# Bf16 copies of the rounded FFN numbers in an early-fusion transformer layer, with new engine orders and a new load plan

## The chip, the cores and the metric

The kernel runs on one core of a Trainium2 chip (trn2). The metric is device time in microseconds (us) for one launch, with all loads and stores in it; a single profiled execution on the chip gives the trace. Engines are named as the profile names them: PE (TensorE, with its weight loads as PEld), DVE (VectorE), ACT (ScalarE), POOL (GpSimd), SP (SyncE, which issues DMAs).

## The reference

Sixteen images of 96x96 are cut into 36 patches each; with a class token and 77 text rows every image has T = 114 rows of width 256. All numbers are float32 in and out.

```python
h = tok(x, W, b, cls, pos, gamma, beta)            # patch embedding and layernorm
h = concatenate([h, txt], axis=1)                  # 37 + 77 = 114 rows
h = h + attn(layernorm(h))                         # 16 heads of 16, causal, latent 128 wide
h = h + ffn(layernorm(h))
# ffn: bitlinear = act_quant(x) @ weight_quant(w).T
#   act_quant:    round(x * 127 / max|x|) clipped, per row
#   weight_quant: round(w / mean|w|) clipped to -1, 0, 1, times the mean
gate = silu(bitlinear(x, w_gate)); up = bitlinear(x, w_up)     # 256 -> 1024
out  = bitlinear(gate * up, w_down)                            # 1024 -> 256
```

## The kernel before, in words

Images go in pairs (i = 0 to 7, x = 0 or 1 in the pair). Each engine has its own program, an order of work written out by hand as a list of calls of small helpers; semaphores tie the lists together, and each engine takes its list strictly in order. Pairs 0 and 1 are a written-out start, `Fori(2, 7)` is a loop with five turns (pairs 2 to 6), and the last pair and what is left over are a written-out end. A turn of the loop holds the attention of pair i and the FFN of the pair or two before it, woven together.

Loads: SP issues the embedding weights (w_emb), the patches, `rows`, the attention weights, the three 1 MB FFN weights (L317) and the text; ACT issues the identity, the first texts and constants. The bias rows for tiles of three images (`rows3`) are loaded by SP as three copies of 37 rows (L344), and DVE adds them up in `ready_bias3` (L751). PE starts with warm-up products on a zero tile (L1153), then `embed` (L1168, L1170) makes tokens: two tiles of an image pair, then four tiles of three images. Tokens of the four late tiles go through `tokn` and are placed in `h` by SP's `place_tokens` (L324, L325); `ln1_stat` (L794) of pair 2 waits until all of the first two late tiles are placed.

Attention of one image: `scores` (L1281, L1271, L1289) into four PSUM banks, `row_max` on DVE (L814, two halves), `split_max` on POOL (L400, L402), `transpose_max` (L1308) and `evac_max` on ACT (L568), `scores_T` (L1298) and `add_max` (L1314), `exp` on ACT (L574), `values` (L1324), `transpose_y` (L1332).

FFN of one image: `centre`, `input_max`, `input_round` on DVE, `transpose_fx` (L1338), `evac_fxT` on ACT (L592), then in halves of 512 columns `gate` (L1347) into the bank G_ps, `tanh` on ACT (L599), the gate product on DVE (L875), `up` (L1355) into the bank U_ps, the up product on DVE (L881). Then `hidden_max` (L887) and small scale steps on DVE, `quant` on ACT (L604: hid times a scale plus a magic number of 1.5 * 2^23, which rounds; written as float32 in `hq`), `transpose_hid` on PE (L1363: eight float32 turnings of 128 columns, four into G_ps and four into U_ps), `evac_hT` on ACT (L609: takes the magic number off and writes bf16), `down` (L1371) and `ffn_out` on DVE (L909), stored by SP (L330). `transpose_hid` in its two halves is tied to both banks that `gate` and `up` use.

The FFN weights are made ternary in the start: `sum_abs` on ACT (gate, up; L614) and DVE (down; L914), `sum_weights` on PE (L1211), `weight_scales` on DVE (L918 to L924), `round_weights` on ACT (L618) and `ternary` on DVE (L929, L931). Before, `sum_weights` stands on PE's list behind the values of image 0, and `weight_scales` on DVE's behind the row maxima of image 1.

## Time and profile before

| | us |
|---|---|
| three runs, median | 251.65 |
| three runs, lowest | 251.33 |
| the profiled execution, its time | 251.18 |
| the profiled execution, its span in the trace | 249.3 |

The third run took 680.68 us. PE is busy for 217.3 us of the span (87%), DVE 175.8 (71%), ACT 143.0 (57%), POOL 67.7 (27%). All times of rows are us from the start of the span. PE's busy time is taken from modelled ends, so that a PE that is always busy may still have slack inside. In a row of the timeline, start and duration come first, then engine, line, operation, result<-operands, count, and in brackets the engine's idle time just before it with what ended it.

### The profile page before, as it was taken

The numbers are of one execution on the slowest core, as the hardware profiler recorded it, in microseconds if no ns is written. First come the engines' busy times: TensorE is split into PE (matmuls) and PEld (weight loads), VectorE is DVE, ScalarE is ACT, GpSimd is POOL, SyncE is SP. The second block draws the span as 40 slices with busy tenths as digits, with TensorE's granted clock in tenths as the row PEclk, the third lists the DMA queues.
The fourth block names the chain that finished last, engine by engine and source line by source line (L and its number), as shares of the span: only waits on it lengthen the run. The fifth ranks groups of instructions, "written<-read, shape, count | busy, mean of one in ns | idle before, by whom it ended". The sixth has DMA issues, their size and how long they took to land.

```text
span 249.3 us, 7371 instructions
## 1 busy us (share of the span) xinstructions
PE 217.3 (87%) x2772; PEld 156.0 (63%) x2772; DVE 175.8 (71%) x411; ACT 143.0 (57%) x209; POOL 67.7 (27%) x208
## 2 busy tenths in 40 slices
PE   7678289897789999999999999999999988947773
PEld 2457167775567587668757876776678566524562
DVE  0162037819979878887888798788878897984940
ACT  2035207477447577576758576766667585564341
POOL 5030002305841153033404231531144054213000
PEclk9999859999999999999999999999999999995955
DMA  6996750000000001000000000010000000000101
GB/s 210 310 395 213 205 159 14 20 21 0 4 22 18 3 12 32 0 0 19 19 0 0 26 11 0 0 37 0 0 19 19 0 3 3 21 20 0 39 0 39
DMA packets 8847, 11.92 MB, mean 48 GB/s; under 512 B 1407, under 2 KB 6815, under 8 KB 8829
## 3 DMA queue, kind: packets, MB, share of 16 engines
...
q10 hardware_dynamic: 758, 0.42, 0.6%
...
## 4 chain that ended last, share of the span: by engine, by line
PE 58%; ACT 10%; SPq 8%; DVE 8%; issue 6%; DMA 6%; POOL 3%; DVEq 0%; POOLq 0%; ACTq 0%
PE GU_ps L1363 6%; PE M L1324 5%; DMA rows<-tok_rows 5%; PE GU_ps L1371 5%; PE S_ps L1289 5%; SPq L344 4%; PE GU_ps L1355 4%; PE GU_ps L1347 4%; PE M L1235 4%; PE S_ps L1298 4%; ACT hT L609 3%; PE GU_ps L1168 3%; ACT hq L604 3%; PE M L1253 3%; DVE nmax L814 3%
## 5 line engine op out<-in xcount | busy, mean ns | idle before, releaser
L814 DVE TENSOR_REDUCE nmax<-S_ps 114x8 f32<-114x912 f32 x32 | 33.9, 1100 | 1.4 <-PE S_ps L1289 1.2
L574 ACT ACTIVATE prob<-S_ps 114x912 f32<-114x912 f32 x32 | 28.9, 928 | 9.3 <-PE S_ps L1314 9.3
L400 POOL TENSOR_TENSOR nmax_p<-nmax,ones 114x16 bf16<-114x16 f32 x16 | 4.2, 264 | 84.0 <-DVE nmax L814 84.0
L599 ACT ACTIVATE th<-GU_ps,xs 114x512 f32<-114x512 f32 x29 | 19.9, 687 | 10.4 <-PE GU_ps L1347 9.4
L881 DVE TENSOR_TENSOR hid<-ga,GU_ps 114x512 f32<-114x512 f32 x29 | 19.7, 681 | 5.1 <-PE GU_ps L1355 4.8
L1168 PE MATMUL GU_ps<-w_emb,pat 128*111 128x256 f32 (+1 forms) x60 | 16.4, 431 | 7.8 <-DVE rows L751 4.5
L875 DVE SCALAR_TENSOR_TENSOR ga<-th,GU_ps 114x512 f32<-114x512 f32 x29 | 19.4, 670 | 3.0 <-ACT th L599 2.8
L1363 PE MATMUL GU_ps<-ident,hq 114*128 114x114 f32 x120 | 16.2, 279 | 4.2 <-ACT hq L604 3.9
L1324 PE MATMUL M<-prob,vone 114*32 114x114 f32 x512 | 18.5, 266 | 1.4 <-ACT prob L574 1.1
L887 DVE TENSOR_REDUCE hs<-hid 114x1 f32<-114x1024 f32 x16 | 19.3, 1208 | 0.3
L604 ACT ACTIVATE hq<-hid,hs 114x1024 f32<-114x1024 f32 x16 | 18.4, 1152 | 1.2 <-DVE hs L901 1.2
L1168 PEld LDWEIGHTS GU_ps<-w_emb,pat 128*111 128x111 f32 (+1 forms) x60 | 11.7, 200 | 11.8 <-issue 6.9
L1355 PE MATMUL GU_ps<-wu,fxT 128*114 128x512 bf16 x58 | 18.0, 392 | 1.0 <-DVE hid L881 0.8
L581 ACT COPY yT<-M 128x456 f32<-128x456 f32 x16 | 8.6, 538 | 17.7 <-PE M L1324 17.6
L1347 PE MATMUL GU_ps<-wg,fxT 128*114 128x512 bf16 x58 | 17.9, 390 | 0.8 <-ACT fxT L592 0.7
L609 ACT ACTIVATE hT<-GU_ps 128x912 bf16<-128x912 f32 x15 | 14.0, 933 | 6.8 <-PE GU_ps L1363 6.8
L1363 PEld LDWEIGHTS GU_ps<-ident,hq 114*128 114x128 f32 x120 | 12.6, 147 | 7.9 <-issue 7.0
L568 ACT COPY maxT<-M 128x456 bf16<-128x456 bf16 x16 | 8.6, 535 | 15.5 <-PE M L1308 15.4
L1324 PEld LDWEIGHTS M<-prob,vone 114*32 114x32 f32 x512 | 11.4, 109 | 9.1 <-issue 8.0
L1298 PE MATMUL S_ps<-qT,kT 32*114 32x114 f32 x512 | 17.1, 269 | 0.0
L1289 PE MATMUL S_ps<-kT,qT 32*114 32x228 f32 x256 | 16.3, 367 | 0.8 <-ACT kT L554 0.8
L1298 PEld LDWEIGHTS S_ps<-qT,kT 32*114 32x114 f32 x512 | 14.2, 174 | 3.5 <-issue 2.7
(163 smaller groups left out, 464.0 us busy)
## 6 DMA issues: line engine op xcount, KB each, us to landing
...
wg_f<-w_gateT SPq DMA_DIRECT2D x1, 1024.0 KB, 11.9
wu_f<-w_upT SPq DMA_DIRECT2D x1, 1024.0 KB, 13.9
wd_f<-w_downT SPq DMA_DIRECT2D x1, 1024.0 KB, 12.6
...
```

Of the source, the lines that this page charges most:

```text
L574: act.activation(prob[0:T, 2 * n:2 * n + 2].rearrange("p g c t -> p g (c t)"), S_ps[0:T, 2 * n:2 * n + 2, 0:4 * T], ACT.Exp).then_inc(s_pr ...
L599: act.activation(th[0:T, x, n], bank[0:T], ACT.Tanh, scale=xs[0:T, x, 2:3]).then_inc(s_th, 1)
L604: act.activation(hq[0:T, x], hid[0:T, x], ACT.Copy, scale=hs[0:T, x, 4:5], bias=MAGIC).then_inc(s_hq, 1)
L609: act.activation(hT[:, x].rearrange("p (b k) t -> p b (k t)", b=2), banks[:, :, 0:IK // 2 * T], ACT.Copy, bias=-MAGIC).then_inc(s_hT, 1)
L814: dve.tensor_reduce(nmax[0:T, x, p * 2 * HPB:(p + 1) * 2 * HPB].rearrange("p (j c) -> p j c", j=2), S_ps[0:T, p * 2:p * 2 + 2, 0:HPB * T]. ...
L1168: pe.matmul(EMB_PS[t][0:r], tile[:, k], w_emb[:, k], start=k == 0, stop=False)
L1289: mm = pe.matmul(S_ps[0:T, j, f * 2 * T:(f + 1) * 2 * T], qT[row(j), f, x * T:(x + 1) * T], kT[row(j), :, f, x * T:(x + 1) * T], start=Fal ...
L1298: mm = pe.matmul(S_ps[0:T, j, c * T:(c + 1) * T], kT[row(j), c % 2, c // 2, x * T:(x + 1) * T], qT[row(j), c // 2, x * T:(x + 1) * T], sta ...
L1324: mm = pe.matmul(YT_ps[at:at + COL, hd // HPB], vone[0:T, x, hd], prob[0:T, hd % 8 // 2, hd // 8 * 2 + hd % 2], start=True, stop=True)
L1347: mm = pe.matmul(bank[0:T], fxT[:, x, k], wg[:, k, n * HALF:(n + 1) * HALF], start=k == 0, stop=k == EK - 1)
L1355: mm = pe.matmul(bank[0:T], fxT[:, x, k], wu[:, k, n * HALF:(n + 1) * HALF], start=k == 0, stop=k == EK - 1)
L1363: mm = pe.transpose(banks[:, half, k * T:(k + 1) * T], hq[0:T, x, at * P:(at + 1) * P], ident[0:T, 0:T])
```

## The change

The rounded numbers get one more pass on ACT: `halve` takes the magic number off `hq` and writes whole numbers of at most 127 as bf16 (`hq_h`). `transpose_hid` turns these: eight bf16 turnings into one bank (U_ps, seen as bf16), one semaphore step in place of two; `evac_hT` is then a plain copy of 912 bf16 columns. G_ps is no longer touched by it.

The lists of PE, DVE, ACT and POOL are written anew. In the loop, PE has `transpose_hid` of an image in one piece behind `up`, the input turnings (`transpose_fx`) come ahead of the hidden turning of the second image, and `gate` and `up` (.., 1, 0) move to the end of the turn before. In the start, `sum_weights` comes ahead of the scores of image 0, and DVE has `sum_abs` of the down weights and `weight_scales` ahead of the first `row_max`; late tiles of the embedding alternate between U_ps and G_ps. In the end, the input turnings and gates of pair 7 come ahead of the hidden turnings of pair 6.

Loads: w_emb in three parts with a semaphore each, waited for part by part; the patches of pair 0, `rows` and the bias rows go from SP's queue to ACT's, the bias rows as 36 + 1 rows instead of 37; the text as 64 + 13 rows instead of 77. Pair 2's first normalisation waits only for its own two images' tokens. There are 8 warm-up products instead of 11.

```diff
+TEXT_FULL = 64
+EMB_PARTS = 3
...
         hT = sb("hT", [P, 2, IK, T], BF16)
...
+        EMB_PS = (M1[:, 0:E], U_ps[:, 0:E], G_ps[:, 0:E], U_ps[:, 0:E], G_ps[:, 0:E], U_ps[:, 0:E])
         WSUM_PS = G_ps[:, 0:3]
...
+        N_TOK = 2 * 32, (BATCH - 2 * WHOLE - 2) * 32
...
                 for m, n in enumerate(tile_images(t)):
+                    landed = ld_tok[0 if n // 2 == WHOLE else 1]
                     sp.dma_start(h[0:NPATCH, n], tokn[m * IMG:m * IMG + NPATCH, t]).then_inc(landed, 16)
                     sp.dma_start(h[NPATCH:IMG, n], tokn[m * IMG + NPATCH:(m + 1) * IMG, t]).then_inc(landed, 16)
...
-            sp.dma_start(w_emb[:], tok_w.rearrange("(k p) e -> p k e", p=P)).then_inc(ld_emb, 16)
-            load_patches(0, ld_pat[0])
-            sp.dma_start(rows[0:FULL], tok_rows[0:FULL]).then_inc(ld_row, 16)
-            sp.dma_start(rows[FULL:ROWS], tok_rows[FULL:ROWS]).then_inc(ld_row, 16)
+            for m in range(EMB_PARTS):
+                k = slice(m * PK // EMB_PARTS, (m + 1) * PK // EMB_PARTS)
+                sp.dma_start(w_emb[:, k], tok_w.rearrange("(k p) e -> p k e", p=P)[:, k]).then_inc(ld_emb[m], 16)
...
-            for m in range(GROUP):
-                sp.dma_start(rows3[m * IMG:(m + 1) * IMG], tok_rows[0:IMG, 0:2]).then_inc(ld_row3, 16)
-            sp.dma_start(rows[ROWS:TRIPLE, 2:4], tok_rows[0:TRIPLE - ROWS, 2:4]).then_inc(ld_row3, 16)
             load_ffn(2, wd_f, w_downT, IK)
-            sp.dma_start(h[IMG:T, 4:BATCH], txt[4:BATCH].rearrange("n t e -> t n e")).then_inc(ld_txt, 16)
+            for a, b in ((0, TEXT_FULL), (TEXT_FULL, TXT)):
+                sp.dma_start(h[IMG + a:IMG + b, 4:BATCH], txt[4:BATCH, a:b].rearrange("n t e -> t n e")).then_inc(ld_txt, 16)
...
+            act.dma_start(pat[:, 0], patches[0]).then_inc(ld_pat[0], 16)
+            act.dma_start(rows[0:FULL], tok_rows[0:FULL]).then_inc(ld_row, 16)
+            act.dma_start(rows[FULL:ROWS], tok_rows[FULL:ROWS]).then_inc(ld_row, 16)
             act.dma_start(ident[:], identity).then_inc(ld_ident, 16)
             act.dma_start(h[IMG:T, 0:2], txt[0:2].rearrange("n t e -> t n e")).then_inc(ld_txt_first, 16)
...
+            for m in range(GROUP):
+                for a, b in ((0, NPATCH), (NPATCH, IMG)):
+                    act.dma_start(rows3[m * IMG + a:m * IMG + b], tok_rows[a:b, 0:2]).then_inc(ld_row3, 16)
+            act.dma_start(rows[ROWS:TRIPLE, 2:4], tok_rows[0:TRIPLE - ROWS, 2:4]).then_inc(ld_row3, 16)
...
-            def evac_hT(i, x, banks=GU_ps):
+            def halve(i, x):
                 n = i * 2 + x
-                act.wait_ge(s_hT_ps, n * 2 + 2)
-                act.activation(hT[:, x].rearrange("p (b k) t -> p b (k t)", b=2), banks[:, :, 0:IK // 2 * T], ACT.Copy,
-                               bias=-MAGIC).then_inc(s_hT, 1)
+                act.wait_ge(s_hq, n + 1)
+                act.activation(hq_h[0:T, x], hq[0:T, x], ACT.Copy, bias=-MAGIC).then_inc(s_hq_h, 1)
+
+            def evac_hT(i, x, bank=U_ps):
+                act.wait_ge(s_hT_ps, i * 2 + x + 1)
+                act.copy(hT[:, x].rearrange("p k t -> p (k t)"), bank.bitcast(BF16)[:, 0:IK * T]).then_inc(s_hT, 1)
...
-            evac_const()
+            sum_abs(1, wu_f, wu)
             evac_k(0)
             gather_patches(3)
+            evac_v(0)
             evac_max(0, 0)
             exp(0, 0, 0)
-            evac_v(0)
             exp(0, 0, 1)
-            gather_patches(4)
-            sum_abs(1, wu_f, wu)
...
             with act.Fori(2, PAIRS - 1) as i:
+                evac_max(i - 1, 1)
                 evac_xnT(i)
-                evac_fxT(i - 2, 0)
-                tanh(i - 2, 0, 0)
-                evac_max(i - 1, 1)
                 exp(i - 1, 1, 0)
                 tanh(i - 2, 0, 1)
                 exp(i - 1, 1, 1)
+                evac_lat(i)
                 evac_q(i)
-                evac_lat(i)
                 evac_fxT(i - 2, 1)
                 evac_k(i)
                 tanh(i - 2, 1, 0)
+                quant(i - 2, 0)
                 evac_yT(i - 1, 1)
                 tanh(i - 2, 1, 1)
+                halve(i - 2, 0)
                 evac_v(i)
-                quant(i - 2, 0)
                 evac_max(i, 0)
+                evac_hT(i - 2, 0)
                 exp(i, 0, 0)
                 exp(i, 0, 1)
-                evac_hT(i - 2, 0)
                 quant(i - 2, 1)
+                halve(i - 2, 1)
                 evac_yT(i, 0)
+                evac_fxT(i - 1, 0)
                 evac_hT(i - 2, 1)
-            evac_fxT(5, 0)
+                tanh(i - 1, 0, 0)
...
             quant(7, 0)
+            halve(7, 0)
             evac_hT(7, 0)
             quant(7, 1)
-            evac_hT(7, 1, S_ps[:, 0:2])
+            halve(7, 1)
+            evac_hT(7, 1, S_ps[:, 0])
...
             embed_norm(0)
             ln1_stat(0, 0)
             ln1_stat(0, 1)
+            ready_bias3()
             ln1_aggr(0)
+            ready_copies()
...
             embed_centre(1)
             embed_norm(1)
             ln1_stat(1, 0)
-            ready_bias3()
+            sum_abs(2, wd_f)
+            ln1_stat(1, 1)
+            weight_scales()
             row_max(0, 0, 0)
             row_max(0, 0, 1)
-            embed_stat(2)
-            ln1_stat(1, 1)
-            embed_aggr(2)
...
             embed_norm(3)
+            ternary(0, wg_f, wg)
+            ln2_stat(0, 0)
+            ln2_aggr(0, 0)
+            ternary(1, wu_f, wu)
...
-                for _ in range(11):
+                for _ in range(8):
...
-                if t == 0:
-                    pe.wait_ge(ld_emb, N_EMB)
                 tile = pat[:, t] if t < WHOLE else pat3[:, t - WHOLE]
                 for k in range(PK):
+                    if t == 0 and k * EMB_PARTS % PK == 0:
+                        pe.wait_ge(ld_emb[k * EMB_PARTS // PK], N_EMB)
                     pe.matmul(EMB_PS[t][0:r], tile[:, k], w_emb[:, k], start=k == 0, stop=False)
...
-            def transpose_hid(i, x, half, banks=GU_ps):
-                pe.wait_ge(s_hq, i * 2 + x + 1)
-                for k in range(IK // 2):
-                    at = half * IK // 2 + k
-                    mm = pe.transpose(banks[:, half, k * T:(k + 1) * T], hq[0:T, x, at * P:(at + 1) * P], ident[0:T, 0:T])
+            def transpose_hid(i, x, bank=U_ps):
+                pe.wait_ge(s_hq_h, i * 2 + x + 1)
+                for k in range(IK):
+                    mm = pe.transpose(bank.bitcast(BF16)[:, k * T:(k + 1) * T], hq_h[0:T, x, k * P:(k + 1) * P], ident_h[0:T, 0:T])
                 mm.then_inc(s_hT_ps, 1)
...
             project_k(0)
+            pe.wait_ge(keff_sb, 1)
+            sum_weights()
             scores(0, 0)
-            pe.wait_ge(dkvT_sb, 1)
+            pe.wait_ge(wscale, 1)
             embed(2)
+            pe.wait_ge(s_v, 1)
             transpose_max(0, 0)
             scores_T(0, 0)
             add_max(0, 0)
-            project_v(0)
-            pe.wait_ge(s_embn, 3)
+            values(0, 0, 0)
+            scores(0, 1)
+            values(0, 0, 1)
+            pe.wait_ge(dkvT_sb, 1)
             embed(3)
-            scores(0, 1)
-            pe.wait_ge(s_v, 1)
-            values(0, 0, 0)
-            values(0, 0, 1)
-            pe.wait_ge(keff_sb, 1)
-            sum_weights()
             pe.wait_ge(s_yT, 1)
...
             with pe.Fori(2, PAIRS - 1) as i:
-                pe.wait_ge(s_fxT, i * 2 - 2)
-                gate(i - 2, 1, 0)
                 scores(i, 0)
-                pe.wait_ge(s_hid, i * 4 - 6)
-                up(i - 2, 1, 0)
...
+                pe.wait_ge(s_hid, i * 4 - 4)
+                transpose_hid(i - 2, 0)
                 add_max(i, 0)
-                pe.wait_ge(s_ga, i * 4 - 4)
-                transpose_hid(i - 2, 0, 0)
-                pe.wait_ge(s_hid, i * 4 - 4)
-                transpose_hid(i - 2, 0, 1)
                 pe.wait_ge(s_k, i * 2 + 2)
                 transpose_y(i - 1, 1)
+                pe.wait_ge(s_hT, i * 2 - 3)
+                down(i - 2, 0)
                 values(i, 0, 0)
                 scores(i, 1)
-                pe.wait_ge(s_hT, i * 2 - 3)
-                down(i - 2, 0)
                 values(i, 0, 1)
-                transpose_hid(i - 2, 1, 0)
+                pe.wait_ge(s_ga, i * 4 - 4)
+                transpose_fx(i - 1, 0)
                 pe.wait_ge(s_res, i * 2 - 3)
-                transpose_hid(i - 2, 1, 1)
-                pe.wait_ge(s_yT, i * 2 + 1)
-                transpose_xn(i + 1)
+                transpose_hid(i - 2, 1)
                 pe.wait_ge(s_y, i * 2)
                 transpose_y(i, 0)
-                pe.wait_ge(s_hT, i * 2 - 2)
-                transpose_fx(i - 1, 0)
-                down(i - 2, 1)
                 pe.wait_ge(s_fxT, i * 2 - 1)
                 gate(i - 1, 0, 0)
-                pe.wait_ge(s_xnT, i + 2)
+                scores_T(i, 1)
                 transpose_max(i, 1)
-                scores_T(i, 1)
+                pe.wait_ge(s_hT, i * 2 - 2)
+                down(i - 2, 1)
+                pe.wait_ge(s_nmT, i * 2 + 2)
+                transpose_xn(i + 1)
                 add_max(i, 1)
+                pe.wait_ge(s_ga, i * 4 - 3)
+                gate(i - 1, 0, 1)
...
             pe.wait_ge(s_ga, 28)
-            transpose_hid(6, 0, 0)
-            pe.wait_ge(s_hid, 28)
-            transpose_hid(6, 0, 1)
-            pe.wait_ge(s_y, 15)
-            transpose_y(7, 1)
-            pe.wait_ge(s_hT, 13)
-            transpose_hid(6, 1, 0)
-            transpose_hid(6, 1, 1)
-            pe.wait_ge(s_hT, 14)
             transpose_fx(7, 0)
             pe.wait_ge(s_prob, 32)
             gate(7, 0, 0, S_ps[:, 0])
             gate(7, 0, 1, S_ps[:, 2])
+            pe.wait_ge(s_hid, 28)
+            transpose_hid(6, 0)
+            pe.wait_ge(s_hT, 13)
+            down(6, 0)
             up(7, 0, 0, S_ps[:, 1])
+            up(7, 0, 1, S_ps[:, 3])
             transpose_fx(7, 1)
...
-            pe.wait_ge(s_ga, 31)
-            transpose_hid(7, 0, 0)
             pe.wait_ge(s_hid, 31)
-            transpose_hid(7, 0, 1)
+            transpose_hid(7, 0)
             pe.wait_ge(s_hid, 32)
             down(7, 0, M1)
-            transpose_hid(7, 1, 0, S_ps[:, 0:2])
-            transpose_hid(7, 1, 1, S_ps[:, 0:2])
+            pe.wait_ge(s_ga, 29)
+            transpose_hid(7, 1, S_ps[:, 0])
+            pe.wait_ge(s_ga, 30)
             down(7, 1, S_ps[:, 2])
```

## Rows read from the trace of the kernel before

**Rows 1.** The chain that ended last: start, duration, engine, tile, line, count
```profile
81.02 0.86 PE S_ps L1289 x16
...
196.43 0.97 PE S_ps L1289 x16
```
**Rows 2.** Busy time by stretch: length, busy per engine, granted clock, DMA share, GB/s
```profile
12.50:27.50 15.00, 12.17 (x85) 9.13 (x85) 5.77 (x16) 7.74 (x13) 2.40 (x6) 1.00 0.82 292
...
27.50:31.80 4.30, 0.00 (x0) 0.01 (x1) 0.55 (x2) 0.00 (x0) 0.00 (x0) 0.77 0.55 163
31.80:37.00 5.20, 5.18 (x13) 3.88 (x14) 1.91 (x2) 0.00 (x0) 0.53 (x2) 0.53 0.59 186
...
56.00:73.20 17.20, 13.36 (x229) 9.68 (x222) 15.31 (x34) 9.60 (x12) 10.01 (x18) 1.00 0.04 9
...
142.40:165.50 23.10, 22.51 (x336) 16.35 (x336) 19.41 (x47) 15.85 (x25) 6.93 (x22) 1.00 0.03 10
```
**Rows 3.** Timeline of the start, all engines
```profile
6.80 11.09 SPq L344 DMA_DIRECT2D rows<-tok_rows  x3
...
21.04 0.40 SPq L317 DMA_DIRECT2D wd_f<-w_downT  x1
...
26.33 1.04 PE L1289 MATMUL S_ps<-kT,qT 32*114 32x228 f32 x16 [0.84 <-ACT kT L554]
31.25 0.42 DVE L751 TENSOR_TENSOR rows<-rows 111x256 f32<-111x256 f32 x1 [10.62 <-DMA rows<-tok_rows]
31.59 2.12 DVE L814 TENSOR_REDUCE nmax<-S_ps 114x8 f32<-114x912 f32 x2
...
31.82 5.21 PE L1168 MATMUL GU_ps<-w_emb,pat 128*111 128x256 f32 x12 [4.45 <-DVE rows L751]
...
39.95 2.28 DVE L914 TENSOR_REDUCE w_abs<-wd_f 128x1 f32<-128x2048 f32 x1
39.96 2.75 PE L1168 MATMUL GU_ps<-w_emb,pat 128*111 128x256 f32 x12
...
55.12 0.43 DVE L794 BATCH_NORM_STATS2 a_st<-h 114x6 f32<-114x256 f32 x1 [6.05 <-DMA h<-tokn]
```
**Rows 4.** DMA issues on the page: queue, count, size, us from issue to landing
```profile
wu_f<-w_upT SPq DMA_DIRECT2D x1, 1024.0 KB, 13.9
wd_f<-w_downT SPq DMA_DIRECT2D x1, 1024.0 KB, 12.6
```
**Rows 5.** Timeline of one turn of the loop
```profile
154.65 1.15 ACT L604 ACTIVATE hq<-hid,hs 114x1024 f32<-114x1024 f32 x1
...
155.26 0.37 PE L1308 MATMUL M<-ident_h,nmax_p 114*128 114x114 bf16 x4
...
155.47 0.60 PE L1355 MATMUL GU_ps<-wu,fxT 128*114 128x512 bf16 x2
...
158.43 0.94 ACT L609 ACTIVATE hT<-GU_ps 128x912 bf16<-128x912 f32 x1
...
161.46 1.00 PE L1363 MATMUL GU_ps<-ident,hq 114*128 114x114 f32 x8
...
162.29 0.58 PE L1217 MATMUL M<-ident,xn 114*128 114x114 f32 x4
```
**Rows 6.** Timeline of the end
```profile
224.24 1.62 PE L1363 MATMUL GU_ps<-ident,hq 114*128 114x114 f32 x8 [2.17 <-ACT hq L604]
...
226.88 0.64 PE L1338 MATMUL GU_ps<-ident,fq 114*128 114x114 f32 x2 [1.02 <-ACT hT L609]
...
228.06 1.93 PE L1347 MATMUL S_ps<-wg,fxT 128*114 128x512 bf16 x4 [0.54 <-ACT fxT L592]
...
239.81 1.14 ACT L604 ACTIVATE hq<-hid,hs 114x1024 f32<-114x1024 f32 x1
...
241.78 1.73 PE L1363 MATMUL S_ps<-ident,hq 114*128 114x114 f32 x8
...
246.52 0.48 DVE L909 SCALAR_TENSOR_TENSOR res<-S_ps,hs,h 114x256 f32<-114x256 f32 x1 [4.01 <-PE S_ps L1371]
```

474 lines of the change are left out of this document (241 added, 233 removed).

## The prediction

> **What bounds the kernel now.** I read the chain that ended last first, to cut the span into stages. The second score products of the loop's first pair start at 81.02, those of the last pair at 196.43 [rows 1]: the start takes 81 us, five turns of the loop take 115.41 us, 23.08 each, and the end takes 249.3 - 196.43 = 52.9 us. Then the busy time by stretch, to see what limits each stage. In a turn PE is busy 22.51 of 23.10 us, DVE 19.41, ACT 15.85, all at the full clock [rows 2]: the loop is bound by PE's list, and only 0.59 us of a turn is a wait that PE shows. Third, the timeline of the start: PE does nothing at all from 27.5 to 31.8, works at half speed from 31.8 to 37 (granted clock 0.53, the lower of its two levels, 1.2 GHz), and from 56 to 73.2 is busy for only 13.36 of 17.20 us [rows 2]. Last the end, where the chain passes from engine to engine and PE waits. So there are three places to gain: start and end by waits, the loop only by less PE work.
>
> **The start.** Step 1: scores of image 0 are there at 26.33 + 1.04 = 27.37, but the first row maximum starts at 31.59, because the bias rows stand ahead of it on DVE and these land only at 31.25; SP needed 11.09 us to issue three copies of 37 rows, and the issue of wd_f waited behind them until 21.04 [rows 3]. After the change these copies stand on ACT's queue with 36 + 1 rows, and what comes last is another thing: DVE does sum_abs of wd_f (2.28 us, [rows 3]) and the scales ahead of the first row maximum, and PE has sum_weights ahead of the scores. So the question is when wd_f lands. Before: 21.04 + 12.6 = 33.6 [rows 3, 4]. wu_f, issued at 4.8, landed 13.9 later [rows 4], about 18.7; behind it now stand three patch loads of 303 KB and wd_f with 1024 KB, 1.93 MB, at the 292 GB/s of the stretch 12.5 to 27.5 [rows 2] 6.6 us: an estimate of 25 if nothing of it moved earlier, and 18.7 at best. I take 24. Then 24 + 2.28, and about 0.7 for five tiny scale operations and 1.3 for scores that could not begin before sum_weights: the row maximum starts at 28.3, 3.3 us earlier. Bounds: 4.2 earlier if wd_f is no issue (27.4, the scores' end), and if wd_f lands at 33.6 as before, 33.6 + 2.28 + 0.7 = 36.6, 5.0 later.
>
> The Trainium skill has two rules on this. "DMA: Bandwidth & Descriptors", section "Issuing engines are not separate DMA queues", says that queues of several engines share the same sixteen DMA engines and that a second issuer saves only issue time: by this alone wd_f would come no earlier, which is the first rival below. The same page, under "Why a DMA increments its semaphore by 16 and not by 1", says that a copy runs on the largest number up to 16 that divides its outer size, so 37 rows run on one engine and 36 on twelve. The 11.09 us for three issues [rows 3] agree with the second; no run here has yet shown the first.
>
> Step 2: the next embedding tile takes 5.21 us at the low clock and 2.75 at the full one [rows 3], after PE's idle 4.3 us. With an idle time of about half that, I take 2.0 of the 2.46 us; bounds 0 and 2.46. Step 3: DVE sits for 6.05 us until tokens are placed [rows 3], with work of pair 0 and 1 behind it; PE pays for it from 56 to 73.2 with 17.20 - 13.36 = 3.84 us idle. Now DVE makes gate and up weights ternary while tokens are placed, and waits for pair 2's tokens only. I take 2.5 of the 3.84; bounds +1 (loss, since rounding on ACT now stands ahead of ternary, which can hold DVE) and -3.84. Issues on ACT: ten more at some 0.40 us each (that of wd_f, [rows 3]) are 4 us of ACT's time in front of its first copy. That copy waits for a PE product whose loads land later than that, so I count 0; without that cover, up to 4 us once. Three warm-up products fewer fall into a wait for loads: 0.
> Start: -3.3 - 2.0 - 2.5 = -7.8 us, between +6 and -10.5.
>
> **The loop.** Turning: eight float32 columns blocks take PE from 161.46 to 162.29, 0.83 us from the start of one group to that of the next; four bf16 turnings (of the maxima) take it from 155.26 to 155.47, 0.21 [rows 5]. So eight cost 0.42, a gain of 0.41, twice a turn: 0.82. Bounds: 0.82, and 0 if eight short turnings into one bank cost as much as now. ACT: halve reads 1024 float32 columns in 114 rows as quant does, 1.15 us [rows 5]; twice 2.30 a turn. evac_hT has the same 912 columns as now (0.94, [rows 5]); I leave it. ACT then has 15.85 + 2.30 = 18.15 of some 22.5 us, so it has room as an engine; what counts is its place in the chain. In the new lists, quant of the first image stands before yT and halve behind the last tanh, and PE reaches the turning only after the products of v, scores_T and the maxima, when up's last product is there. I followed the new lists through one turn with these durations: PE waits about 0.3 us for the maxima's copy (evac_max now follows halve), 0.3 for the second image's halve, and 0.2 for input_round, 0.8 together, against 0.59 now. A turn is 23.08 - 0.82 + 0.2 = 22.5, five turns -3.0 us. If the 0.59 vanished too, 21.7 and -7. Behind PE stands DVE with 19.41 us of work and dependent steps; it would be felt below about 21.5. If halve stood uncovered on PE's path, PE would wait 2.30 a turn and what turning saves would fall into that wait: 25.4 a turn, +11.5.
>
> **The end.** From 222 to 228 PE waits 2.17 for hq, 1.02 for hT and 0.54 for fxT, 3.73 us, in front of pair 7's first gate [rows 6]. The new order puts pair 7's input turning and gates ahead of the hidden turnings of pair 6, so that these waits have work in them. I take 2.5 of them. Pairs 5 and 6 have turnings at 0.41 less; part of these lies in waits: 1.0. In the last image the path gets halve (1.15) twice, but turning there costs 1.73 at the low clock and PE is held by the product before it: quant ended at 239.81 + 1.14 = 240.95, turning began at 241.78 [rows 6]. New: halve until 242.1, turning at half of 1.73 until 243.0, against 243.5; the first halve pushes all of this back by about 0.5. Sum 0.
> End: -3.5 us; bounds +3.5 (three halves uncovered) and -6.
>
> **The sum.** -7.8 - 3.0 - 3.5 = -14.3. The profiled execution took 251.18 us, its span 249.3; the median of the runs is 0.47 above it, 251.65. 251.18 - 14.3 = 236.9, on the median's scale 237.
>
> **The rivals.**
> First: the weights become the gate of the start. The row maximum waits for all three FFN weights, which before it did not. Speaks for it: wd_f landed at 33.6 and the DMA engines had work until then; against it: SP's issue of it stood behind the copies of 37 rows. Price: 5.0 later instead of 3.3 earlier, and the clock's 2.0 lost as PE idles longer, 10.3 us more than the forecast: 247. It decides from a landing later than about 28.
> Second, on the other side: halve stands on PE's path. Place: transpose_hid, behind which add_max, values and the next scores stand on PE's list. Price 25.4 a turn, so 14.5 more than the forecast in the loop, and 7 in the end: 258.5. It decides once PE's wait there exceeds the 0.41 saved. For it: ACT's list is taken in order and has exps in front; against: the new PE order puts some 5 us of other products between up and turning.
> Third: the loop gives nothing, because DVE's 19.41 and its waits take over at 23.1; start and end as forecast, less 1: 241.
> Fourth: the waits vanish wholly: start -10.5, loop -7, end -5.5: 229.
>
> **How the numbers follow.** The forecast case, 231 to 243, has 0.54; the weights' gate 0.12; halve on the path 0.08; an idle loop gain 0.13; the large gain 0.13. A measurement of this kernel tells about 2% from no change, 5.0 us: faster is below 246.6. The forecast, the third and the fourth are faster, and a third of the first: 0.84. Same has most of the first: 0.09. Slower: 0.07. The range leaves one in ten on each side: 228 to 247.
>
> **What would show it.** Right: first row maximum at 28 to 29 and wd_f landed at 22 to 25; no PE row at a clock of 0.5 between 27 and 40; score products of pair 2 near 73; a spacing of 22.5; eight bf16 turnings in 0.4 to 0.5 from start to start; halve 1.15; gate of pair 7 before the hidden turnings with waits under 1.5. Wrong: DVE idle on a weight load in front of sum_abs, a PE row of transpose_hid waiting for hq_h for more than 0.4 in each turn, or turnings of 0.1 us and over each.

## The result, and the profile after

The changed kernel takes 240.16 us (median of four runs, 239.52 to 240.53) against 251.33 and 251.65 us of the kernel before; the ratio is 0.9547, 95% interval 0.9508 to 0.9585. (Two runs of the kernel before, at 680.68 and 503.04 us, are left out, and the ratios here and below set only the fast runs of both kernels against each other, so that they can differ from the quotient of the medians.) The profiled execution took 239.96 us, its span is 238.4 us: 10.9 less than before, where the forecast had 14.3 less. The sum lies in the range, but it is made up otherwise than forecast. The stages are cut at the group of score products (L1309 now, L1289 before) that opens pair 2 and the one that opens pair 7, both from PE's timeline, which shows them 0.16 us earlier than the chain in [rows 1] does:

```profile
80.30 1.00 PE L1309 MATMUL S_ps<-kT,qT 32*114 32x228 f32 x16
191.79 1.00 PE L1309 MATMUL S_ps<-kT,qT 32*114 32x228 f32 x16
```

| stage | before | after | difference | forecast |
|---|---|---|---|---|
| start, to pair 2 | 80.86 | 80.30 | -0.56 | -7.8 |
| five turns | 115.41 | 111.49 | -3.92 | -3.0 |
| end, from pair 7 | 53.03 | 46.61 | -6.42 | -3.5 |

(One `up` of two products, 0.6 us of PE, now lies ahead of these marks and lay behind them before; so 0.6 us of the end's gain belongs to the start.)

The busy time by stretch of the changed kernel; columns: span, PE, PEld, DVE, ACT and POOL busy with instruction counts, PE's clock, DMA share, GB/s. They answer to [rows 2].

```profile
17.75:24.60 6.85, 0.00 (x0) 0.00 (x0) 2.21 (x11) 0.76 (x3) 1.25 (x4) 0.66 1.06 335
24.60:31.50 6.90, 6.87 (x23) 5.43 (x23) 4.38 (x6) 2.97 (x7) 0.39 (x1) 0.60 1.06 187
...
56.00:73.20 17.20, 14.99 (x253) 11.25 (x252) 14.95 (x38) 8.72 (x13) 7.39 (x18) 1.00 0.06 16
...
102.69:124.99 22.30, 21.70 (x349) 16.01 (x340) 19.42 (x47) 17.32 (x28) 7.20 (x22) 1.00 0.04 10
```

What to see: the empty stretch of PE has not gone. It has moved from 27.5 to 31.8 up to 17.75 to 24.60 and is longer, and 6.9 us at a mean granted clock of 0.60 follow it. A turn is 0.78 us shorter, and nearly all of that is PE work: 22.51 to 21.70, while what PE waits stays at 0.6.

The timeline of the start says who makes PE wait; it answers to [rows 3]:

```profile
5.83 2.06 ACTq L507 DMA_DIRECT2D rows<-tok_rows  x6
6.58 1.58 SPq L321 DMA_DIRECT2D wd_f<-w_downT  x1
...
8.20 13.78 SPq L348 DMA_DIRECT2D h<-txt  x2
...
14.64 0.18 DVE L750 TENSOR_SCALAR first_h<-first_h 32x114 bf16<-32x114 bf16 x1 [3.09 <-DMA ident_h<-consts]
...
21.91 0.43 DVE L770 TENSOR_TENSOR rows<-rows 111x256 f32<-111x256 f32 x1 [3.96 <-DMA rows<-tok_rows]
...
24.63 1.02 PE L1237 MATMUL M<-ident,xn 114*128 114x114 f32 x4 [6.88 <-DVE xn L825]
...
28.25 2.64 PE L1255 MATMUL M<-xnT,w_q 128*128 128x228 f32 x8
28.70 2.29 DVE L933 TENSOR_REDUCE w_abs<-wd_f 128x1 f32<-128x2048 f32 x1 [2.17 <-DMA wd_f<-w_downT]
...
33.51 0.36 PE L1231 MATMUL GU_ps<-w_abs,ones 128*128 128x3 f32 x2 [0.95 <-ACT wu L625]
...
35.45 2.84 PE L1188 MATMUL GU_ps<-w_emb,pat 128*111 128x256 f32 x12
35.58 2.12 DVE L833 TENSOR_REDUCE nmax<-S_ps 114x8 f32<-114x912 f32 x2 [1.09 <-PE S_ps L1309]
```

Three loads hold DVE one after the other: the constants until 14.64, the bias rows (issued by 8.2) until 21.91, wd_f (the down weights) until 28.70. The addition of the bias rows (L770) stands ahead of the normalisation of pair 0 on DVE's new list, so the turning (the transpose on PE) of xn, the normalised rows of pair 0, starts at 24.63 instead of 18.21 before, and the first row maximum at 35.58 instead of 31.59.

Two of the changed kernel's DMA rows, against 13.9 and 12.6 us in [rows 4]:

```profile
wu_f<-w_upT SPq DMA_DIRECT2D x1, 1024.0 KB, 15.7
wd_f<-w_downT SPq DMA_DIRECT2D x1, 1024.0 KB, 22.1
```

One turn (timeline of PE and ACT), against [rows 5]:

```profile
127.71 1.05 ACT L617 ACTIVATE hq_h<-hq 114x1024 bf16<-114x1024 f32 x1
...
130.13 0.57 PE L1382 MATMUL GU_ps<-ident_h,hq_h 114*128 114x114 bf16 x8
...
130.92 0.41 PE L1334 MATMUL S_ps<-maxT,const_h 32*114 32x456 bf16 x4 [0.22 <-ACT maxT L576]
...
134.41 1.06 ACT L617 ACTIVATE hq_h<-hq 114x1024 bf16<-114x1024 f32 x1
135.52 0.57 PE L1382 MATMUL GU_ps<-ident_h,hq_h 114*128 114x114 bf16 x8
136.07 0.62 PE L1352 MATMUL M<-ident,yT 128*114 128x128 f32 x4
```

Eight bf16 turnings take 0.57 us, the second group 0.55 from its start to that of the next row, and neither group waits; the second image's numbers are ready at 135.47, 0.05 us before PE comes to them.

### The profile page after: what moved, and what is told of

It reads as the page before. It is cut to its first block, busy times and chain, and to the rows that moved or that the text cites. A ratio compares the mean times of both kernels' runs of the same rounds, so it can differ in the third digit from the quotient of the medians.

```text
span 238.4 us, 7386 instructions
## 1 busy us (share of the span) xinstructions
PE 208.9 (88%) x2769; PEld 151.2 (63%) x2769; DVE 174.7 (73%) x411; ACT 155.4 (65%) x225; POOL 66.1 (28%) x208
## 4 chain that ended last, share of the span: by engine, by line
PE 55%; DVE 14%; issue 10%; ACT 7%; DMA 6%; POOL 5%; ACTq 2%; DVEq 0%; POOLq 0%
DVE nmax L833 7%; PE S_ps L1318 7%; DMA rows<-tok_rows 6%; PE GU_ps L1390 5%; PE S_ps L1309 5%; PE M L1255 4%; PE M L1344 4%; PE GU_ps L1367 3%; PE GU_ps L1375 3%; PE M L1352 3%; PE M L1246 2%; PE GU_ps L1188 2%; PE M L1264 2%; PE S_ps L1291 2%; PE M L1328 2%
## 5 line engine op out<-in xcount | busy, mean ns | idle before, releaser
L401 POOL TENSOR_TENSOR nmax_p<-nmax,ones 114x16 bf16<-114x16 f32 x16 | 4.8, 301 | 65.0 <-DVE nmax L833 65.0
L900 DVE TENSOR_TENSOR hid<-ga,GU_ps 114x512 f32<-114x512 f32 x29 | 19.8, 682 | 1.8 <-PE GU_ps L1375 0.6
L1375 PE MATMUL GU_ps<-wu,fxT 128*114 128x512 bf16 x58 | 17.5, 383 | 0.9 <-DVE res L928 0.8
L617 ACT ACTIVATE hq_h<-hq 114x1024 bf16<-114x1024 f32 x16 | 16.9, 1053 | 0.3
L407 POOL TENSOR_TENSOR h<-h,y 114x256 f32 (+1 forms) x16 | 11.7, 728 | 18.0 <-DVE y L845 17.9
L1309 PE MATMUL S_ps<-kT,qT 32*114 32x228 f32 x256 | 16.5, 367 | 0.1
L1390 PE MATMUL GU_ps<-wd,hT 128*114 128x256 bf16 x112 | 14.7, 274 | 1.8 <-ACT hT L621 1.8
L1255 PE MATMUL M<-xnT,w_q 128*128 128x228 f32 x64 | 14.6, 373 | 0.0
L621 ACT COPY hT<-GU_ps 128x912 bf16<-128x912 bf16 x15 | 13.8, 922 | 0.9 <-PE GU_ps L1382 0.7
L1390 PEld LDWEIGHTS GU_ps<-wd,hT 128*114 128x114 bf16 x112 | 11.7, 131 | 3.7 <-ACT hT L621 2.3
## 6 DMA issues: line engine op xcount, KB each, us to landing
wu_f<-w_upT SPq DMA_DIRECT2D x1, 1024.0 KB, 15.7
wd_f<-w_downT SPq DMA_DIRECT2D x1, 1024.0 KB, 22.1
```

Of the source, the lines that this page charges most:

```text
L900: dve.tensor_tensor(hid[0:T, x, n * HALF:(n + 1) * HALF], ga[0:T, x, n], bank[0:T], ALU.mult).then_inc(s_hid, 1)
L1255: mm = pe.matmul(M1[:, f * 2 * T:(f + 1) * 2 * T], w_q[:, k, f * P:(f + 1) * P], xnT[:, k], start=k == 0, stop=k == EK - 1)
L1309: mm = pe.matmul(S_ps[0:T, j, f * 2 * T:(f + 1) * 2 * T], qT[row(j), f, x * T:(x + 1) * T], kT[row(j), :, f, x * T:(x + 1) * T], start=Fal ...
L1375: mm = pe.matmul(bank[0:T], fxT[:, x, k], wu[:, k, n * HALF:(n + 1) * HALF], start=k == 0, stop=k == EK - 1)
L1390: mm = pe.matmul(bank[0:T, 0:E], hT[:, x, k], wd[:, k], start=k == 0, stop=k == IK - 1)
```

## The experiments

Times are medians, each beside the kernel before on the same chip (its medians there: 250.13, 250.15, 250.81 and 250.0). Marks are the same two groups of score products, so start, loop and end can be compared across chips; a turn is a fifth of the loop. Start, turn and end come from one profiled execution each. Where loop and end are the same code, in seven of these kernels, they agree to 0.01 and 0.07 us, whatever the chip; the start hangs on loads and differs more from one execution to the next.

| run | time | ratio to before, 95% | start | turn | end |
|---|---|---|---|---|---|
| before | 251.65 | | 80.86 | 23.08 | 53.03 |
| after | 240.16 | 0.9508 to 0.9585 | 80.30 | 22.30 | 46.61 |
| e1 bias late | 237.34 | 0.9439 to 0.9556 | 80.22 | 22.29 | 46.61 |
| e2 gate late | 239.46 | 0.9522 to 0.9651 | 80.15 | 22.29 | 46.58 |
| e3 both late | 235.34 | 0.9362 to 0.9492 | 75.91 | 22.29 | 46.62 |
| e4 rows first | 241.25 | 0.9590 to 0.9709 | 81.94 | 22.29 | 46.59 |
| e5 halve alone | 258.57 | 1.0371 to 1.0590 | 80.38 | 24.05 | 55.08 |
| e6 halve twice | 250.10 | 1.0026 to 1.0220 | 80.34 | 23.48 | 50.76 |
| e7 old end | 248.11 | 0.9973 to 1.0055 | 80.18 | 22.29 | 55.16 |
| e8 loads alone | 246.37 | 0.9826 to 0.9980 | 76.98 | 23.10 | 53.24 |
| e9 constants late too | 233.17 | 0.9244 to 0.9374 | 72.79 | 22.30 | 46.63 |
| e10 turn twice | 244.41 | 0.9640 to 0.9794 | 80.30 | 22.81 | 49.07 |
| e11 maxima first | 254.56 | 1.0079 to 1.0206 | 80.75 | 23.35 | 55.31 |
| e12 ACT's start | 231.17 | 0.9246 to 0.9353 | 71.76 | 22.30 | 46.56 |

**The start: e1 to e4.** e1 and e2 undo one of the two suspected waits each, e3 both, e4 loads the bias rows earlier. e1, on DVE's list:

```diff
             ln1_stat(0, 1)
-            ready_bias3()
             ln1_aggr(0)
...
             ln1_stat(1, 0)
+            ready_bias3()
             sum_abs(2, wd_f)
```

> The changed kernel with the addition of the three-image bias rows put back behind the statistics of pair 1 on DVE's list. Theory 1 (the bias rows stand in the way): DVE no longer waits 4.0 us in front of the first normalisation, the turning of the normalised rows moves from 24.6 to about 20.6 and PE's empty stretch of 6.9 us shrinks to about 3; but the first score products still wait for the down weights, so they move from 34.5 only to about 32, and the time falls by 1 to 3 us, to 237 to 239. Theory 2 (the weights gate decides all of it): the turning moves too, but the wait reappears in full in front of the sum over the down weights, and the time stays within 1 us of 240.

Measured: 237.34 us. The turning of xn came at 20.48 instead of 24.63, and then the next wait stood there, in DVE's and PE's timeline:

```profile
28.84 2.29 DVE L933 TENSOR_REDUCE w_abs<-wd_f 128x1 f32<-128x2048 f32 x1 [6.14 <-DMA wd_f<-w_downT]
...
31.27 0.56 PE L1231 MATMUL GU_ps<-w_abs,ones 128*128 128x3 f32 x2 [5.02 <-DVE w_abs L933]
```

The 4.2 us won at xn are idle again from 26.25 on. (The profiled execution took 239.86 us, the other four 237.01 to 237.52, so its mark, 80.22, shows less of the gain than the median does.)

In e2 the sums over the up and down weights on ACT and DVE, the scales on DVE and `sum_weights` on PE go back behind the first attention; PE's list:

```diff
-            pe.wait_ge(keff_sb, 1)
-            sum_weights()
             scores(0, 0)
-            pe.wait_ge(wscale, 1)
             embed(2)
...
             values(0, 0, 1)
+            pe.wait_ge(s_k, 2)
+            sum_weights()
...
```

> The changed kernel with the sums over the gate-up and down weights and the scale steps put back behind the first attention (sum_weights behind the values of image 0, into another bank). Theory 1 (bias rows): the turning stays at 24.6, and the score products move from 34.5 to about 32, since only the sum on ACT in front of k and the wait for the down weights go; time 237 to 239. Theory 2 (weights gate): score products at 30 or before and 3 to 4 us less, 236 to 237.

Measured: 239.46 us, and a start of 80.15: 0.7 us below the changed kernel's median, with intervals that overlap. The mark gives 0.15. The bias rows still held xn until 24.89, and by then wd_f is nearly there.

e3 has both edits, with the bias rows' addition right ahead of the first row maximum; on DVE's list:

```diff
             ln1_stat(0, 1)
-            ready_bias3()
...
             ln1_stat(1, 0)
-            sum_abs(2, wd_f)
             ln1_stat(1, 1)
-            weight_scales()
+            ready_bias3()
             row_max(0, 0, 0)
...
             ln1_norm(1, 0)
+            sum_abs(2, wd_f)
...
             row_max(0, 1, 1)
+            weight_scales()
```

> Both at once: the bias rows are added just ahead of the first row maximum, and the weight sums stand behind the first attention. If the two waits follow each other (both theories have a part), the score products come at about 26 and the first row maximum at about 27, 8 us earlier than in the changed kernel, and at least half of it reaches the end: 233 to 236. If other waits take over in the start (patches of the late tiles, tokens, the rounding of weights on ACT), the score products move just as much and the score products of pair 2 stay near 80: 238 to 240.

Measured: 235.34 us, the start at 75.91. Against the changed kernel's 240.16 (on another chip) the two alone gave 2.8 and 0.7, together 4.8: they are waits one behind the other, and whoever removes one meets the other. What DVE waits for now is a third load, the constants; its timeline and PE's:

```profile
15.05 0.18 DVE L750 TENSOR_SCALAR first_h<-first_h 32x114 bf16<-32x114 bf16 x1 [4.25 <-DMA ident_h<-consts]
...
20.77 0.61 PE L1237 MATMUL M<-ident,xn 114*128 114x114 f32 x4 [3.00 <-DVE xn L825]
```

e4 leaves the lists as in the change and moves the bias rows' seven issues up on ACT's queue, right behind `rows`.

```diff
             act.dma_start(rows[FULL:ROWS], tok_rows[FULL:ROWS]).then_inc(ld_row, 16)
+            for m in range(GROUP):
+                for a, b in ((0, NPATCH), (NPATCH, IMG)):
+                    act.dma_start(rows3[m * IMG + a:m * IMG + b], tok_rows[a:b, 0:2]).then_inc(ld_row3, 16)
+            act.dma_start(rows[ROWS:TRIPLE, 2:4], tok_rows[0:TRIPLE - ROWS, 2:4]).then_inc(ld_row3, 16)
             act.dma_start(ident[:], identity).then_inc(ld_ident, 16)
```

> The changed kernel with the seven small loads of the bias rows put right behind rows on ACT's queue, ahead of the identity, the texts and the constants. If their place in the queue sets the landing, DVE's addition comes at 14 to 17 instead of 21.9, and the run looks like the one with the addition moved back: 237 to 239. If the landing is set by the other queue's backlog on the same DMA engines, the addition stays at 20 to 22 and the time within 1 us of 240, or gets worse, since the constants come later.

Measured: 241.25 us, the start 1.6 us longer. The addition of the bias rows started at 23.02, now without a wait of its own, so that the row does not tell when they landed; the constants, now queued behind these copies, were waited for until 19.80 (14.64 without the edit), and DVE came to the addition late. Issuing one small load earlier only made another the last one.

**e8: the loads without the new lists.** The kernel before, with SP's and ACT's issues and their semaphores taken from the change (the diff ahead, down to the issues of `rows3`), and with pair 2's wait for its own tokens alone; engine lists as before:

```diff
-                    dve.wait_ge(ld_txt, N_TXT)
-                    dve.wait_ge(ld_tok[0 if i is 2 else 1], N_TOK)
+                    dve.wait_ge(ld_txt, 2 * N_TXT)
+                    dve.wait_ge(ld_tok[0 if i is 2 else 1], N_TOK[0 if i is 2 else 1])
```

> The kernel before with the new load plan alone (first patches, rows and the copies of 36 and 1 rows on ACT's queue, embedding weights in three parts, the long text in two). Engine orders as before. Theory (the two waits follow each other, and without the new orders neither the bias rows nor the weights of the third FFN matrix stand in front of the first row maximum for long): bias rows are there at about 22 against 31.25, the first row maximum 27 to 28.5 against 31.59, second scores of pair 2 at 76 to 79 against 81, the time -2 to -5. Rival (the loads are bound by the sixteen DMA engines and the tokens of pair 2 decide later): row maximum earlier, but scores of pair 2 within 1 us of 81, the time within 1 us.

Measured: 246.37 us; its runs spread from 242.96 to 248.05 and those of the kernel before on that chip from 245.99 to 251.73, so that the time alone decides little. The mark, from one of the longer executions, says more: 76.98, 3.9 us earlier than before. But the first row maximum, expected at 27 to 28.5, came at 32.10, 0.5 later than before, as DVE's timeline shows:

```profile
14.96 0.18 DVE L737 TENSOR_SCALAR first_h<-first_h 32x114 bf16<-32x114 bf16 x1 [5.51 <-DMA ident_h<-consts]
...
32.10 1.11 DVE L820 TENSOR_REDUCE nmax<-S_ps 114x8 f32<-114x912 f32 x1 [8.02 <-PE S_ps L1295]
...
50.77 0.43 DVE L800 BATCH_NORM_STATS2 a_st<-h 114x6 f32<-114x256 f32 x1 [3.91 <-DMA h<-tokn]
```

The bias rows were out of the way (added at 23.67 without a wait), but the constants came 3.3 us later than before (11.65), and with them the scores. The gain lies behind the first row maximum: the next embedding tile takes 2.84 us instead of 5.21, and the wait for tokens is 3.91 instead of 6.05. The same loads with the new lists give 80.30, of which 0.6 is the `up` that these lists have ahead of the mark. So the load plan gains about 3.9 in the start, and the new lists lose about 2.7 of it. e3, the new lists without the waits for the bias rows and for the weights, stands at 75.91: these two waits cost 4.4, and the rest of the new lists gains some 1.7. The wait for the constants came with the load plan.

**e9: the third wait.** e3, and `ready_earlier`, the DVE instruction that waits for the constants, moved from ahead of the first normalisation to behind it.

```diff
             embed_stat(0)
-            ready_earlier()
             embed_aggr(0)
...
             ln1_aggr(0)
+            ready_earlier()
             ready_copies()
```

> The kernel with both gates late (the bias rows' addition and the weights' scales each put back behind the first attention), and on top of it the DVE instruction that waits for the constants (they land at 15.0 us) moved from ahead of the first tile's normalization to behind it. Theory (the constants are a third wait of the same kind, met by DVE 4.25 us long): turning of xn at 17 to 18 against 20.77, first scores at 26.3 to 28.5 against 29.55, scores of pair 2 at 73 to 75 against 75.91, the time 1 to 3 us below 235.3. Rival (ACT's sum over the gate weights, 2.1 us from 16.0, and PE's folding of the attention weights, done at 17.8, hold the start in any case): scores of pair 2 within 0.6 of 75.9, the time the same.

Measured: 233.17 us, the start at 72.79, turning of xn at 17.54. The stretches that were empty and slow, columns as above:

```profile
17.75:24.60 6.85, 4.82 (x26) 3.86 (x25) 2.24 (x5) 4.00 (x9) 0.00 (x0) 1.00 1.06 336
24.60:31.50 6.90, 6.06 (x82) 4.58 (x83) 2.52 (x5) 2.84 (x5) 1.33 (x4) 1.00 1.07 183
```

And the first row maximum, from DVE's timeline:

```profile
27.53 2.12 DVE L833 TENSOR_REDUCE nmax<-S_ps 114x8 f32<-114x912 f32 x2 [5.44 <-PE S_ps L1309]
```

The DMA engines move about the same 336 and 183 GB/s as in the changed kernel, but PE works, at the full clock throughout, and the first row maximum is 4.1 us ahead of the kernel before. The start is 8.1 us shorter than before, close to what was forecast for the change itself.

**The halving pass: e5, e11, e6.** e5 is the kernel before with `halve` and the bf16 turning in one bank, orders and loads as before; the loop's lists of ACT and PE:

```diff
                 quant(i - 2, 0)
+                halve(i - 2, 0)
                 evac_max(i, 0)
...
-                transpose_hid(i - 2, 0, 0)
                 pe.wait_ge(s_hid, i * 4 - 4)
-                transpose_hid(i - 2, 0, 1)
+                transpose_hid(i - 2, 0)
```

> The kernel before with the halving pass and the turning of bf16 numbers in one bank only; engine orders, loads and everything else as before. Theory (turning saves PE 0.26 to 0.41 per image, and the pass lies beside other work): PE's rows of turning 0.83 to about 0.57 each image, a turn 22.3 to 22.8 us against 23.08, the start unchanged (second scores of pair 2 within 0.7 of 81), the end -1 to +2 since three halvings have less cover there; the time 0.98 to 1.00 of before. Rival (without the new orders the halving stands on PE's path, since evac_hT and quant of the next image wait behind it): PE shows a wait of 0.5 to 1.1 on hq_h twice a turn, a turn of 23.5 to 25, the time 1.01 to 1.05.

Measured: 258.57 us, a turn of 24.05 and an end 2.05 longer; the rival was right. PE's work falls to 22.20 us a turn, but it waits 1.85. Not where the rival looked: the turning hardly waits for `hq_h`, but `add_max` in front of it waits for the copy of the maxima, which stands behind rounding and halving on ACT (timeline of PE and ACT):

```profile
109.50 0.37 PE L1321 MATMUL M<-ident_h,nmax_p 114*128 114x114 bf16 x4
...
110.07 1.06 ACT L611 ACTIVATE hq_h<-hq 114x1024 bf16<-114x1024 f32 x1
...
111.04 0.52 ACT L570 COPY maxT<-M 128x456 bf16<-128x456 bf16 x1
...
111.61 0.41 PE L1327 MATMUL S_ps<-maxT,const_h 32*114 32x456 bf16 x4 [1.30 <-ACT maxT L570]
```

The maxima are turned by 109.87, and their copy starts at 111.04. e11 moves one line:

```diff
                 quant(i - 2, 0)
-                halve(i - 2, 0)
                 evac_max(i, 0)
+                halve(i - 2, 0)
```

> The kernel before with the halving pass and bf16 turning alone (24.07 us a turn), with one line moved: in the loop, ACT copies the turned maxima of the next image ahead of the first halving, no longer behind it. Theory (the halving hurts there by its place in ACT's list: PE waits 1.30 us for the maxima's copy, which stands behind rounding and halving): the wait falls to 0.3, a new one of 0.3 to 0.7 for the halved numbers appears, a turn of 23.2 to 23.6, the time 2.5 to 4.5 us below 258.6. Rival (the added 2.1 us of ACT's work as such lengthens the turn): turn within 0.2 of 24.07.

Measured: 254.56 us, a turn of 23.35. PE's waits in the same place:

```profile
110.26 0.41 PE L1327 MATMUL S_ps<-maxT,const_h 32*114 32x456 bf16 x4 [0.27 <-ACT maxT L570]
...
111.22 0.57 PE L1375 MATMUL GU_ps<-ident_h,hq_h 114*128 114x114 bf16 x8 [0.55 <-ACT hq_h L611]
```

So 0.70 of the 0.97 us by which e5 had lengthened a turn came from the pass's place ahead of one 0.52 us copy. e6 asks how much room the new lists leave it: the changed kernel with the pass done twice.

```diff
                 act.wait_ge(s_hq, n + 1)
+                act.activation(hq_d[0:T, x], hq[0:T, x], ACT.Copy, bias=-MAGIC).then_inc(s_hq_d, 1)
                 act.activation(hq_h[0:T, x], hq[0:T, x], ACT.Copy, bias=-MAGIC).then_inc(s_hq_h, 1)
```

> The changed kernel with the halving pass done twice per image (the first into a spare tile that nobody reads). ACT's work in a turn goes from 17.32 to 19.4 of 22.3 us. Theory (the pass lies beside PE's work in the loop and is partly on the path only in the end): turn longer by at most 0.5, end longer by 1.05 to 3.2, sum +2 to +6 us. Rival (the pass already stands on PE's path in the loop): turn longer by 1.5 to 2.1, sum +9 to +14 us.

Measured: 250.10 us; a turn 1.18 longer (PE's work 21.76, its waits 1.74), the end 4.15 longer. The turn lies between the theory and the rival; the end is above the theory's 3.2, and the time, 9.9 more, is in the rival's range. The second image's turning now waits, in PE's timeline:

```profile
139.21 0.57 PE L1385 MATMUL GU_ps<-ident_h,hq_h 114*128 114x114 bf16 x8 [0.81 <-ACT hq_h L620]
```

In the changed kernel the same instruction had 0.05 us to spare. The pass is covered, but for the second image with no margin: of 2.1 us more, ACT's engine would have room for all, and PE's chain feels 1.2.

**e10: is PE's list the bound of a turn?** Each group of eight bf16 turnings is done twice.

```diff
                 pe.wait_ge(s_hq_h, i * 2 + x + 1)
-                for k in range(IK):
+                for k in [*range(IK), *range(IK)]:
```

> The changed kernel with each group of eight bf16 turnings done twice, one behind the other, into the same bank (the second writes the same numbers). Theory (PE's list sets a turn of the loop, so PE work taken away or added moves it one for one): turn +1.0 to +1.2 us from 22.30, start unchanged, end +1.1 to +3 us, the time +6.5 to +9 us. Rival (the turn is held by the steps between ACT, DVE and GpSimd, and PE's waits of 0.58 us and what stands around the turnings would take the addition in): turn +0 to +0.5, the time +1 to +4 us.

Measured: 244.41 us, a turn 0.51 longer. This misses the theory's +1.0 to +1.2 and touches the rival's upper bound, but the theory's price was wrong, not its mechanism, as the stretch of one turn shows:

```profile
103.19:126.00 22.81, 22.30 (x364) 16.77 (x355) 19.43 (x47) 17.46 (x28) 7.18 (x22) 1.00 0.03 10
```

PE's work rose by 0.60, from 21.70 to 22.30, and not by the 1.0 to 1.2 that the theory had added: sixteen turnings in a row take far less than twice eight. In PE's timeline the second group takes 0.81 us to the start of the next row, where the changed kernel's takes 0.55:

```profile
136.90 0.97 PE L1382 MATMUL GU_ps<-ident_h,hq_h 114*128 114x114 bf16 x16
137.71 0.60 PE L1352 MATMUL M<-ident,yT 128*114 128x128 f32 x4
```

PE's waits fell from 0.60 to 0.51, and the turn took the rest. Work on PE's list counts nearly one for one.

**e7: the end.** The changed kernel with pair 7's input turnings and gates back behind pair 6's hidden turnings (ACT's and DVE's lists there likewise). PE's list:

```diff
             pe.wait_ge(s_ga, 28)
+            pe.wait_ge(s_hid, 28)
+            transpose_hid(6, 0)
+            pe.wait_ge(s_hT, 13)
+            down(6, 0)
+            pe.wait_ge(s_res, 13)
+            transpose_hid(6, 1)
+            pe.wait_ge(s_hT, 14)
             transpose_fx(7, 0)
             pe.wait_ge(s_prob, 32)
             gate(7, 0, 0, S_ps[:, 0])
             gate(7, 0, 1, S_ps[:, 2])
-            pe.wait_ge(s_hid, 28)
-            transpose_hid(6, 0)
-            pe.wait_ge(s_hT, 13)
-            down(6, 0)
             up(7, 0, 0, S_ps[:, 1])
...
```

> The changed kernel, but behind the loop the input turning and gates of pair 7 stand behind the hidden turnings of pair 6 again, as before the change. Theory (the new place of these gates fills the waits for hq, hq_h and hT): up to the scores of pair 7 nothing changes, the end is 2.5 to 5 us longer (46.6 to 49 to 51.6), the time +2.5 to +5. Rival (the end became shorter by cheaper turnings and by what ACT and GpSimd do earlier there): the end longer by under 1 us.

Measured: 248.11 us, the end 55.16 against 46.61: 8.55 longer, more than the theory allowed. Two stretches from 24 us behind the mark on, in e7:

```profile
215.64:223.64 8.00, 4.16 (x27) 3.11 (x28) 3.11 (x9) 4.40 (x5) 1.27 (x4) 0.61 0.06 17
223.64:231.64 8.00, 6.89 (x22) 4.15 (x22) 4.43 (x8) 2.03 (x4) 0.58 (x3) 0.54 0.00 0
```

And the same stretches of the changed kernel:

```profile
215.79:223.79 8.00, 5.74 (x45) 3.95 (x46) 7.62 (x18) 7.11 (x10) 1.85 (x7) 1.00 0.06 17
223.79:231.79 8.00, 4.55 (x30) 2.98 (x27) 5.22 (x13) 5.90 (x6) 0.38 (x2) 0.77 0.05 15
```

e7 gets 49 PE instructions done in 16 us, at granted clocks of 0.61 and 0.54; the changed kernel 75, the first half at 1.00. Summed over all stretches of the end, PE is busy 37.94 us in e7 and 33.63 in the changed kernel, idle 17.22 and 12.98: of the 8.55 us half (4.24) are waits and half (4.31) longer products, which are the low clock that comes with the waits.

**e12: a version beyond the change.** e9, with ACT's sum over the gate weights moved into a wait ahead of the first maxima's copy, and the first gathering of patches behind the copy of the queries.

```diff
             evac_wq(1)
-            sum_abs(0, wg_f, wg)
             evac_kv()
...
             evac_lat(0)
-            gather_patches(2)
             evac_q(0)
+            gather_patches(2)
...
             evac_v(0)
+            sum_abs(0, wg_f, wg)
             evac_max(0, 0)
```

> The version with all three waits of the start moved, and on top of it two moves in ACT's list: the sum over the gate weights (2.1 us) goes from ahead of the folded attention weights' copy to behind the values of the first pair, where ACT idles 3.4 us; the first gathering of patches goes behind the copy of the queries. Theory (ACT's copies are what PE waits for now in the start, 1.21 and 0.82 us in front of projections): first scores at 24.6 to 25.7 against 26.43, scores of pair 2 at 71.2 to 72.1 against 72.79, the time 0.7 to 1.6 us below 233.2. Rival (the stretch up to the loop is held by DVE's and ACT's rounding of the FFN weights and what was won runs out there): first scores earlier, but those of pair 2 within 0.4 of 72.8, the time within 0.5.

Measured: 231.17 us, the start at 71.76, one more microsecond, as the theory said; the time is 2.0 below e9's, more than its 0.7 to 1.6. It was timed on another chip than e9, and the two ratios to the kernel before, 0.9309 and 0.9300, don't tell them apart; the mark does. Both are some 7 to 9 us below the changed kernel.

## Why the prediction was right or wrong

**The start, step 1: wrong, with the sign.** The forecast had the first row maximum 3.3 us earlier; it came 4.0 later. What failed is the sentence that after the change "what comes last is another thing", wd_f. The diff puts the addition of the bias rows ahead of pair 0's normalisation, where before it stood ahead of the row maxima only. The step asked when those rows are issued, and took that for when they are there. They were issued by 8.2 and could be added at 21.91. The constants were not looked at: they came 3 us later than before (14.64 against 11.65 on DVE), and e8, with the old lists, shows that this is the load plan's doing. wd_f itself landed at 6.58 + 22.1 = 28.7, not at 24. The estimate counted from wu_f's landing at 18.7, but wu_f came at 4.61 + 15.7 = 20.3, and behind it counted only what stood ahead of wd_f on SP's queue, while ACT's queue and the text draw on the same DMA engines; how much each of these made is open. e1, e2, e3 and e9 price these waits: moving all three waits out of the way takes the row maximum from 35.58 to 27.53 and the mark from 80.30 to 72.79.

The Trainium skill, "DMA: Bandwidth & Descriptors", section "Issuing engines are not separate DMA queues", says that DMAs interleave on the same engines whoever issues them, and that a second issuer saves issue time and no more. The trace agrees: the copies of the bias rows took 11.09 us to issue on SP [rows 3] and 2.06 on ACT, and could be used only some 14 us after it; wd_f, issued 14.5 us earlier than before, landed only 4.9 earlier. The prediction had that rule and weighed it for wd_f alone. That the 11.09 us came from the 37 rows, as the prediction read them, is not shown: in the changed kernel SP needs 13.78 us to issue two copies of the text, of 64 and 13 rows (row at 8.20), with the same megabytes in front of them.

**Steps 2 and 3: right in sum, in part by luck.** Between the first row maximum and the mark, 2.0 for the clock and 2.5 for the tokens' wait were forecast, 4.5; the row maximum lost 4.0 and the mark gained 0.56, so 4.55 came back in between. The clock's term holds: the next embedding tile takes 2.84 us instead of 5.21. The tokens' term was too large: DVE no longer waits for them, but PE's idle time from 56 to 73.2 falls from 3.84 to 2.21, by 1.6. The rest is work that changed sides: `project_v` of pair 0 (1.1 us) and `sum_weights` now stand ahead of the row maximum, and one more `up` behind it. And a stretch at the low clock there still was, ahead of the row maximum, since PE's idle time had moved.

**The loop: right in sum, a little better.** Turnings saving 0.82 a turn: PE's work fell by 0.81, but that the turnings made all of it is not shown, and the agreement is in part luck. Eight of them were priced at 0.42 from start to start; in the changed kernel they take 0.57 and 0.55, against 0.83 [rows 5], so that their own rows give some 0.55 a turn. In e5 and e11, where they are exchanged within the old orders, PE's work falls only to 22.20 and 22.07. Stretches of one turn, e5 and then e11:

```profile
104.49:128.54 24.05, 22.20 (x348) 15.68 (x340) 19.44 (x47) 17.91 (x27) 6.95 (x22) 1.00 0.03 10
104.18:127.54 23.36, 22.07 (x348) 15.68 (x340) 19.43 (x47) 17.75 (x27) 6.95 (x22) 1.00 0.03 10
```

So a part of the 0.81 came with the new orders. Waits of 0.8: they stayed at 0.60, so 22.30 and not 22.5. The halving takes 1.05 us, not 1.15. That it stays off PE's path is the lists' doing, as e5 and e11 show: alone it costs 0.97 a turn, and with the orders the sum is -0.78.

**The second rival** (halving on PE's path) did not happen in the changed kernel, but it is real: e5 is it, by way of the maxima's copy and at +0.97 a turn instead of +2.3. **The first rival** (the weights as gate) was half right: wd_f landed at 28.7, past its point of 28, and DVE waited 2.17 us for it. But PE's sum of the weights then waited 0.95 us for ACT's sum over the up weights (row at 33.51), not for wd_f, and e2 shows that the bias rows came first, and that removing the weights' gate alone gives next to nothing.

**The end: right in sign, two terms mis-sized.** The waits filled by pair 7's gates were put at 2.5 of 3.73; the order is worth 8.55 (e7), since PE's idle time there also cost the clock, which the step left out. The turnings were put at 1.0 gained and the halving at 0; together they cost 2.05 in the old order (e5). -8.55 and +2.05 make -6.5, near the -6.4 measured, though e5 and e7 differ in more than these two, and 0.6 of the -6.4 is the `up` that moved. For the last image by itself, 0 was about right: from the first turning of pair 7 (237.60 before, 227.35 now) to the end of the span it takes 11.7 us before and 11.05 now.

**What stays open.** The new lists with the old float32 turning were not tried: in the new order G_ps holds another image's numbers when the second image is turned, so that float32 has no second bank there. What the bf16 numbers are worth within the new lists is therefore known only from PE's rows (some 0.55 of the 0.81 us a turn) and not from a run. The three parts of w_emb, the eight warm-up products and the text's two parts were not tried one by one.
